# First halves of an attention batch normalised in the next batch, with the transfers and roundings around it moved

## The edit

On VectorE the normalisation and rounding of the first half (`normalise`, `high_od` with j = 0) move from the end of a batch to the second quarter of the next one; the last batch keeps its own normalisation at its place. The masking of the reciprocals moves behind the turn of layer 0 and the last maxima (first half), and behind the next maxima and V0's copy (second half). GpSimd's `split_od` of the first half follows into the next batch. On SyncE's queue the spreading of Q (`Qz`) is issued ahead of the store and load of the first half's reciprocals. ScalarE narrows the first half of Q later, beside the second. In the opening, the rounding of the weights (`Wh`, `Wl`), of batch 0's G, and their rests come later, and in batch 0 ScalarE takes V0 of the next batch ahead of its own V, and the second half of Q two exponentials later.

```diff
--- before.py
+++ after.py
@@ -401,14 +401,14 @@
                         wait_use(sp, misc_ready, before(at), "V1", 1)
                         past(sp, g_split, at, 2, 0, 0)
                     load_g(at.b(2))
-                keep_recips(at, 0)
-                load_recips(at, 0)
                 if has_front(at):
                     if at.b() == 0:
                         sp.wait_ge(zeroed_pool, 1)
                     evicted(sp, at, "q1")
                     for h in range(HR):
                         sp.dma_start(Qz[n][h::HR, h, :], qs[h::HR, :]).then_inc(q_spread[n], 16)
+                keep_recips(at, 0)
+                load_recips(at, 0)
                 if at.b() == 1:
                     sp.dma_start(last_mask[:], mask[B - 1].to_broadcast([C, T])).then_inc(last_mask_in, 16)
                 if has_front(at):
@@ -468,19 +468,19 @@
                 if more:
                     split_g(pool, at, 1)
                 spread_max(at, 1)
-                if at.b() == 0:
-                    split_g(pool, START, 0)
-                    split_g(pool, START, 1)
+                if back:
+                    split_od(before(at), 0)
                 if not at.b() < 2:
                     root(before(at))
                 spread_max(at, 2)
+                if not back:
+                    split_g(pool, START, 0)
+                    split_g(pool, START, 1)
                 if back:
                     split_od(before(at), 1)
                 spread_max(at, 3)
                 if more:
                     spread_max(following(at), 0)
-                if not is_last(at):
-                    split_od(at, 0)
                 if more and has_front(following(at)):
                     split_g(pool, following(at), 0)
 
@@ -599,11 +599,11 @@
                 if back:
                     raw(before(at), 1)
                 exps(at, 0, 0, 1, 2, 3)
+                if more:
+                    evict_v(at, 0)
                 if not back:
                     evict_first_v(0)
                     evict_first_v(1)
-                if more:
-                    evict_v(at, 0)
                 layer0(at, "M")
                 if not back:
                     nc.scalar.copy(Kz1[:, 2:4], zero[:, :, None].to_broadcast([C, 2, T])).then_inc(zeroed_act, 1)
@@ -618,15 +618,17 @@
                 if more:
                     evict_v(at, 1)
                     evict_q(at, 0)
-                    narrow_q(at, 0)
                 layer0(at, "S")
                 raw(at, 0)
                 exps(at, 2, 0, 1)
-                if more:
+                if more and back:
                     evict_q(at, 1)
                 layer0(at, "QA")
                 exps(at, 2, 2, 3)
                 if more:
+                    if not back:
+                        evict_q(at, 1)
+                    narrow_q(at, 0)
                     narrow_q(at, 1)
                 exps(at, 3, 0, 1, 2, 3)
 
@@ -635,10 +637,6 @@
         @block.vector
         def _(dve):
             dve.memset(Vz[:, 0], 0.0).then_inc(zeroed_dve, 1)
-            dve.wait_ge(qk_in, 16)
-            dve.tensor_copy(Wh[:], WQKV[:, 0:2, :]).then_inc(wh_ready, 1)
-            dve.wait_ge(wh_ready, 1)
-            dve.tensor_tensor(Wl[:], WQKV[:, 0:2, :], as32(Wh[:]), ALU.subtract).then_inc(wh_ready, 1)
             dve.wait_ge(first_in, 16)
             dve.tensor_copy(i2b[:], stacked).then_inc(setup, 1)
             dve.tensor_copy(bones[:], onesbd[:, :, 0:1].to_broadcast([C, 2, CH])).then_inc(setup, 1)
@@ -829,6 +827,10 @@
                     spread_first_k(0)
                     dve.wait_ge(nb_in, 16)
                     dve.tensor_scalar(nb[:], nb[:], 0.0, NEG, ALU.is_le, ALU.mult).then_inc(setup, 1)
+                    dve.wait_ge(qk_in, 16)
+                    dve.tensor_copy(Wh[:], WQKV[:, 0:2, :]).then_inc(wh_ready, 1)
+                    dve.wait_ge(wh_ready, 1)
+                    dve.tensor_tensor(Wl[:], WQKV[:, 0:2, :], as32(Wh[:]), ALU.subtract).then_inc(wh_ready, 1)
                     maxima(At(0), 0)
                     dve.wait_ge(mx_taken, 2)
                     widen(At(0), 0, 1)
@@ -858,10 +860,8 @@
                 more, back = has_front(at), at.b() > 0
                 if back:
                     recips(before(at), 1)
-                    mask_recips(before(at), 1)
                 maxima(at, 1)
                 if not back:
-                    high_g(START)
                     src = take(dve, at, "bo")
                     nc.vector.tensor_tensor(bo[:], src[:, 0:1], bcol[:, 2:3], ALU.add).then_inc(out_sem(at, "bo"), 1)
                     dve.wait_ge(zeroed_dve, 1)
@@ -872,8 +872,13 @@
                     evict_first_v(1)
                     spread_first_k(1)
                     spread_first_q(1)
+                if back:
+                    mask_recips(before(at), 1)
                 if more:
                     mask_rows(at)
+                if back:
+                    normalise(before(at), 0)
+                    high_od(before(at), 0)
                 if back and at.b(-2) >= 0:
                     norm(before(at))
                 if back and at.b(-2) >= 0:
@@ -881,15 +886,17 @@
                 maxima(at, 2)
                 if more:
                     front(at, "V1")
+                if not back:
+                    high_g(START)
                 if back:
                     normalise(before(at), 1)
                 layer0(at, "S")
                 if back:
                     high_od(before(at), 1)
                 recips(at, 0)
-                mask_recips(at, 0)
                 layer0(at, "turn")
                 maxima(at, 3)
+                mask_recips(at, 0)
                 if back:
                     tail(at, 0)
                 if is_last(at):
@@ -900,9 +907,8 @@
                     nc.vector.tensor_copy(WOh[:], WO[:]).then_inc(wo_high, 1)
                     dve.wait_ge(wo_high, 1)
                     nc.vector.tensor_tensor(WOl[:], WO[:], as32(WOh[:]), ALU.subtract).then_inc(wo_rest, 1)
-                normalise(at, 0)
-                if not is_last(at):
-                    high_od(at, 0)
+                if is_last(at):
+                    normalise(at, 0)
                 if more:
                     maxima(following(at), 0)
                     layer0(at, "PM")
```

## The computation

```python
# layer 0, both ways round (q of one input, k and v of the other)
attn = softmax(einsum('bhni,bhnj->bhij', q, k) * scale)       # 16 x 16 per head
res  = einsum('bhnd,bhde->bhne', v, attn) @ proj.T
x1   = transpose(rgb + res_p2r) + transpose(geo + res_r2p)
# layer 1: q, k, v all from ctx_4096
scores = einsum('bnqhd,bnkhd->bnhqk', qh, kh) * scale + where(km > 0, 0, -1e9)
attn = softmax(scores)                                        # 64 x 64 per chunk and head
out  = einsum('bnhqk,bnkhd->bnqhd', attn, vh).reshape(N, T, C) @ W_out.T + b_out
out  = out.transpose(0, 2, 1) * masks + x1
y    = (out - mean(out)) * rsqrt(var(out) + 1e-5)             # over the 1,024 tokens
```

## Baseline

| what | value |
|---|---|
| time, median of 3 runs | 453.73 us (449.48 to 454.71) |
| profiled execution | 453.75 us, its span 451.9 us |
| TensorE (PE) busy | 408.2 us, 90% |
| VectorE (DVE) busy | 341.2 us, 75% |
| ScalarE (ACT) busy | 254.5 us, 56% |
| GpSimd (POOL) busy | 229.6 us, 51% |
| TensorE's mean granted clock | 0.989 of full |
| DMA, hardware queue | 50.5% of 16 engines, 76.03 MB |

### Its profile

The page is one execution under the profiler, slowest core; times in us unless marked ns, Lnnn a source line. Parts: engine busy times, 40 slices in busy tenths (PEclk is TensorE's granted clock), DMA queues, the critical chain, the costliest instruction groups (busy, mean ns, idle before and its releaser), DMA issues.

```text
span 451.9 us, 18484 instructions
## 1 busy us (share of the span) xinstructions
PE 408.2 (90%) x7857; PEld 311.9 (69%) x7857; DVE 341.2 (75%) x619; ACT 254.5 (56%) x614; POOL 229.6 (51%) x232
## 2 busy tenths in 40 slices
PE   8887998999899897998979989898998989989984
PEld 3676777677677766776767776776777667766852
DVE  7968658687886849768498686878858597786675
ACT  8774846647473663836528465474736647364340
POOL 5636346374644626436264453646446275454543
PEclk9998999999999999999989999999999999999998
DMA  7732656446473553746437464464736547552502
GB/s 228 291 110 94 205 166 224 155 141 242 141 245 124 197 181 118 238 132 222 136 113 249 140 214 141 132 253 141 245 125 202 177 121 234 164 207 87 175 30 93
DMA packets 31929, 77.20 MB, mean 171 GB/s; under 512 B 4648, under 2 KB 11176, under 8 KB 31848
## 3 DMA queue, kind: packets, MB, share of 16 engines
q1 hardware_dynamic: 31848, 76.03, 50.5%
HBM read 53.79 MB, written 10.42 MB: 142 GB/s over the span
## 4 chain that ended last, share of the span: by engine, by line
DVE 40%; DMA 25%; PE 23%; issue 10%; ACT 1%; DVEq 1%; POOLq 0%; POOL 0%
DMA rbs<-kept 17%; DVE nmx L784 9%; DMA kept<-rc 8%; DVE rc L796 6%; DVE On L808 5%; DVE Vz L748 4%; PE sc L1059 4%; DVE Gh L823 3%; PE misc L964 3%; PE misc L925 2%; PE pv L1091 2%; DVE rc L802 2%; DVE R L686 2%; PE misc L941 2%; PE dn L1107 2%
## 5 line engine op out<-in xcount | busy, mean ns | idle before, releaser
L441 POOL TENSOR_TENSOR mex<-nmx,i2b 128x512 bf16<-128x512 bf16 x127 | 130.3, 1046 | 145.6 <-DVE nmx L784 145.6
L581 ACT ACTIVATE PT<-sc,nb 128x256 f32<-128x256 f32 x256 | 103.9, 476 | 87.9 <-PE sc L1073 87.7
L784 DVE TENSOR_REDUCE nmx<-mx 128x8 bf16<-128x512 f32 x128 | 81.4, 675 | 4.3 <-PE mx L1049 3.9
L1059 PE MATMUL sc<-Qz,ks 64*64 64x128 f32 x2048 | 73.1, 279 | 0.6 <-ACT Qz L528 0.3
L1059 PEld LDWEIGHTS sc<-Qz,ks 64*64 64x64 f32 x2048 | 56.7, 134 | 14.5 <-issue 13.3
L808 DVE TENSOR_TENSOR On<-On,rbs 128x512 f32<-128x512 f32 x31 | 24.8, 798 | 45.3 <-DMA rbs<-kept 44.8
L447 POOL TENSOR_TENSOR Odl<-On,Odh 128x512 fp32r<-128x512 f32 x30 | 38.9, 1297 | 29.5 <-DVE Odh L813 29.5
L1107 PE MATMUL dn<-PT,third 128*32 128x128 f32 x1024 | 40.3, 273 | 7.1 <-DVE nmx L784 4.6
L1091 PEld LDWEIGHTS pv<-PT,Vz 128*32 128x32 f32 x2048 | 31.7, 109 | 21.2 <-issue 16.1
L309 POOL TENSOR_TENSOR Gl<-G,Gh 128x512 fp32r<-128x512 f32 x32 | 40.7, 1291 | 10.0 <-DVE Gh L823 10.0
L925 PE MATMUL misc<-Gh,Wh 128*128 128x512 f32 x60 | 27.6, 460 | 19.4 <-DVE Vz L748 19.1
(11 more groups left out here) (134 smaller groups left out, 794.1 us busy)
## 6 DMA issues: line engine op xcount, KB each, us to landing
XT<-xT_in SPq DMA_DIRECT2D x16, 512.0 KB, 5.6
GT<-gT_in SPq DMA_DIRECT2D x16, 512.0 KB, 6.5
X<-x_in SPq DMA_DIRECT2D x16, 512.0 KB, 3.3
rbs<-kept SPq DMA_DIRECT2D x31, 256.0 KB
G<-g_in SPq DMA_DIRECT2D x15, 512.0 KB, 4.4
maskb<-mask_in SPq DMA_DIRECT2D x15, 512.0 KB, 4.1
Qz<-qs SPq DMA_DIRECT2D x60, 128.0 KB, 3.2
y_out<-R SPq DMA_DIRECT2D x15, 512.0 KB, 5.0
```

Source lines behind the costliest of these rows:

```text
L441: nc.gpsimd.tensor_tensor(mex[:, n % 2, r], nmx[:, n % 2, r, :, None].to_broadcast([C, 2 * HR, CH]), i2b[:, None, :].to_broadcast([C, 2 * ...
L581: nc.scalar.activation(PT[:, n % 2, c].rearrange("p (r a) q -> p r (a q)", r=RG), SC[:, :, C * c:C * c + C], ACT.Exp, bias=nb[:, col:col + ...
L784: nc.vector.tensor_reduce(nmx[:, n % 2, r, :], MX[r][:].rearrange("p (h k) -> p h k", k=CH), AX_X, ALU.max, negate=True).then_inc(mx_taken, 1)
L1059: ins = pe.matmul(SC[o, r, C * c:C * c + C], ks[k, par, tokens(s, c)], slots(Qz[par][k, :, tokens(s, c)], e), start=(c == 0), stop=False, ...
```

## On the chip

The edit saved 5.8% of the run time.

| | before | after |
|---|---|---|
| median | 454.22 us (449.48 to 454.80, 4 runs) | 425.69 us (424.51 to 428.02, 4 runs) |
| ratio, 95% interval | | 0.9425 (0.9376 to 0.9473) |
| profiled execution: its own time, its span | 453.75 us, 451.9 us | 424.51 us, 422.7 us |
| TensorE busy | 408.2 us, 90% | 404.7 us, 96% |
| VectorE busy | 341.2 us, 75% | 333.8 us, 79% |

The change made the kernel 5.75% faster by the ratio. The medians of this table alone give 0.937, just outside the interval; in two later series the kernel before took 451.31 and 452.85 us in the median of 7 runs each, which gives 0.943 and 0.940. The medians, ratios and intervals of the experiments leave out two slow runs, of 515.01 us (everything but the move) and of 444.29 us (the move with the later masking).

What follows compares the result with a forecast made beforehand. TensorE was taken as busy 90% of the span, its idle time where the change acts made by VectorE. 453.7 - 25.7 (gains) + 6 (given back) = 434 us; range 424 to 447 us for 8 in 10.

Steps and rivals of the forecast that it cites:

- The main cause: VectorE stands still ahead of the first half's normalisation until the reciprocals return from memory, 5.22 us in the batch shown, delaying work behind.
- V0's copy (19.1 us): TensorE's waits in 12 batches for VectorE's copy of V0, which frees a bank; forecast gain 19.1 us.
- the maxima (4.6 us): TensorE's waits for VectorE's row maxima, queued behind the first half's normalisation; forecast gain 4.6 us.
- 2 us (the opening): In the opening, the weights' roundings leave the front; forecast gain perhaps 2 us.
- what comes back: Second quarter's added VectorE work (0.94 + 0.42 us) and the second half's later normalisation delay layer 0's softmax; 6 us given back.
- The feared side: Longer second quarter makes TensorE wait 2 us for maxima or softmax in each of 14 batches: 28 us, near 456 us.
- The second half's normalisation: Its masking now stands behind the maxima and V0, its transfer lands later, and it may wait about 1 us.
- ScalarE's later narrowing of Q: On ScalarE, the late narrowing of Q may hold the next denominators some tenths of a us.

## Afterwards

### Why the prediction was right, and which term was mis-sized

**The main cause, right.** The prediction said that VectorE's stand-still ahead of the first half's normalisation, while the reciprocals went to memory and back, held up everything behind it, and that TensorE's waits for V0's copy (19.1 us) and for the maxima (4.6 us) came from there. Both waits are gone after the change. VectorE waited 44.8 us for these transfers before and 4.0 us after, and none of this at the moved normalisations. With nothing moved and only this wait taken away (the half multiplied by reciprocals that had long landed) the kernel took 430.75 us, 4.8% less than before, and V0's copy was no longer waited for. With only the first half's normalisation, rounding and rest moved to the next batch it took 434.38 us, 4.0% less.

**The sum.** The forecast took 19.1 us (V0's copy), 4.6 us (the maxima) and 2 us (the opening) from 453.7 us and gave back 6 us for VectorE's added work ahead of layer 0's softmax: 434 us. Measured were 425.7 us, 8 us below that and near the low end of the range of 424 to 447 us. The 23.7 us came as forecast, the opening gave 1.6 us for the 2 us put down. The term of 6 us for what comes back is the one that was mis-sized. Between the profiled spans the gain was 29.2 us against 19.7 us in the sum; these 6 us and 3.5 us of busy time (below) are the difference. The runs show two halves of the term.

- What was charged is real. With the move alone TensorE's wait for layer 0's turn (VectorE's transpose of its exponentials) rose from 4.5 to 12.9 us, 8.4 us against 6. One more rounding of 0.43 us in that stretch, in the finished kernel, cost about 6 us in all, so VectorE has little or no slack there.
- What was left out is a credit. The change also moves the first half's masking (0.60 us) from in front of layer 0's turn to behind it; the prediction counted only the masking in front of the next maxima. Added to the move, this brought the wait for the turn from 12.9 down to 2.1 us, though in part perhaps because TensorE then waited for Q instead. In the finished kernel it is 4.4 us, as before, so the net of this term is about nothing. That is luck as far as the prediction goes: it had neither the credit nor what makes it usable.

**What was not priced at all.** The prediction gave no term to the order on SyncE's queue, which issues the store and load of the reciprocals and the four transfers that spread Q over the heads. This order decides whether that credit can be kept. With the move and the first half's later masking, but the queue in the old order, the kernel took 437.38 us: SyncE waited for the masking and then for the store, and issued Q's spread behind both, so that TensorE waited 13.0 us for Q. With Q's spread ahead, as the whole change has it, 0.2 us of this wait are left. No run adds the new queue order alone to the move and the later masking, so how the last third of the gain divides between it, ScalarE's order, the second half's masking and the opening is not shown.

**The parts do not add up singly.** Everything but the move, taken alone, made the kernel 11.7% slower (504.77 us). There the later masking and the four issues ahead of the store made the transfer about 3.9 us later in the batch read, VectorE waited for it on the spot, and TensorE, idle longer, ran at a lower mean clock; the old queue order in the same kernel gave back about 23 us (481.60 us). Once the half is normalised a batch later, the late transfer costs next to nothing. The move makes the transfer's lateness cheap, and the other parts then spend this lateness on the turn and on Q.

**The rest of the 29.2 us.** TensorE's busy time fell by 3.5 us for the same matmuls. Before, behind a stand-still of 2.41 us (229.14 us from the span's start), the granted clock was 0.63 over the next 3.4 us, and a pass of 32 score matmuls took 1.75 us there, where most take 1.10 us. After the change TensorE's longest stand-still is 1.3 us, and the mean granted clock rose from 0.989 to 0.995. With only VectorE's wait taken away the busy time was already 404.5 us. The prediction had no term for this.

**The feared side.** A longer second quarter that would hold TensorE up 2 us a batch, the prediction's way to 456 us, did not come: the wait for the turn is 0.3 us in each of 15 batches. The second half's normalisation, said to wait perhaps 1 us, waited in two of 15 batches, 0.89 and 0.81 us; the other 2.29 us of the 4.0 us are the last batch's own first half, which was not moved. No wait for ScalarE's later narrowing of Q appears among TensorE's waits.

### What to carry to other kernels

Where an engine waits in program order for a trip to memory and back, use the result one stage later, and look first at what queues up behind the wait: here 44.8 us of VectorE's waits cost TensorE 23.7 us. Small pieces of work that then stand in front of the next hand-over can go behind it, but each can make something else late, so follow the result to its consumer through the issuing queue: here a store that waited for its data held up the transfers of Q behind it, and TensorE 13.0 us. Do not judge the parts of such a change singly; all but the move cost 11.7% alone, and on top of the move they were worth 1.8 points (ratio 0.9605 to 0.9425).

### What the runs showed of the hardware that was not expected

**Two VectorE instructions take longer while GpSimd works.** In the kernel after, the same product of 128x512 takes 0.68 us at 218.05 and 1.14 us at 224.63. GpSimd's timeline:

```profile
215.76 2.09 POOL L441 TENSOR_TENSOR mex<-nmx,i2b 128x512 bf16<-128x512 bf16 x2
219.27 1.29 POOL L447 TENSOR_TENSOR Odl<-On,Odh 128x512 fp32r<-128x512 f32 x1 [1.42 <-DVE Odh L811]
...
223.18 2.04 POOL L441 TENSOR_TENSOR mex<-nmx,i2b 128x512 bf16<-128x512 bf16 x2 [1.65 <-DVE nmx L782]
```

At 218.05 GpSimd is idle; at 224.63 it works until 225.22, and VectorE's product ends 0.55 us behind that. The rounding of G, 128x1024, takes 0.69 us at 212.53 with GpSimd idle and took 1.09 us at 231.27 in the kernel before, where GpSimd was at work until 231.81. All 31 instances of the product in the kernel after follow this: the 17 with GpSimd idle took 0.68 to 0.69 us, the 14 that overlap a GpSimd instruction 1.07 to 1.52 us. The Trainium skill, page "SBUF — State Buffer", section "Who interferes with whom", says that the two engines share one pair of ports as an exclusive lock, which a VectorE instruction with two SBUF inputs contends for; the two durations of the product agree with it. A move of an instruction can thus change its own price, or another's, by 0.4 us and more: with GpSimd's `split_od` gone from in front of it, G's rounding went from 1.1 us (13 of 16 instances before) to 0.69 us.

**The clock after a stand-still.** In the kernel with everything but the move, TensorE stands still for 3.86 us up to 227.70. The busy time of each engine in two stretches around it (start:end, length, the engines' busy us and instructions, then the granted clock PEclk, the DMA share and GB/s):

```profile
218.00:223.00 5.00, 5.00 (x100) 3.64 (x88) 0.51 (x1) 1.57 (x4) 0.00 (x0) 1.00 0.24 84
227.70:231.90 4.20, 4.20 (x72) 3.08 (x72) 4.13 (x8) 0.58 (x1) 3.57 (x4) 0.50 0.23 83
```

Behind it the granted clock is 0.50, that is 1.2 instead of 2.4 GHz, for these 4.2 us, and the scores take 1.92 us in the chain, where they take 1.03 us in the kernel after. Not every stand-still is followed by this: behind 1.76 us in the kernel before (up to 206.61) the granted clock was 1.00 over the next 3.3 us. Over the kernel with everything but the move the mean clock is 0.931, TensorE's busy time 430.1 us against 404.7 us in the kernel after. The Trainium skill, page "Advanced Engine Details and Errata", section "Clock Domains", says that on trn2 the array's clock is gated to 1.2 GHz when it is idle; this trace agrees in so far as the 1.2 GHz stand right behind the idle stretch, while the array is already busy again.

**Issuing a transfer takes SyncE's time.** The four transfers of Q's spread took 2.38 us to issue one after the other, about as long as one takes to land (median 2.4 us in the same kernel). The Trainium skill, page "DMA: Bandwidth & Descriptors", section "Issuing engines are not separate DMA queues", calls the time to start a transfer usually small beside the transfer itself. Here one issue of about 0.6 us is a quarter of that, four in a row are as long as one transfer, and their place in the queue cost about 23 us.
